# Four attention layers on eight cores: masks, length counts, feed-forward chunks, one iteration and the filler products

## The diff under test

One iteration of the recurrence less, and a filler of 176 instead of 224 columns in it. The mask product of a masked attention (layer 1's self-attention) is split: two of its four banks are done in a piece "mask" of its own, placed before the scores. The products that add the length mask come behind the score products instead of ahead of them, and only they wait for it. The length count is one instruction with an accumulated sum instead of a comparison and a reduction. Layer 3's first feed-forward product goes in four pieces of one chunk instead of two of two. The order strings are new. All counts in FILLERS are zero; the 8 fillers at the start (FIRST_FILLERS) and those of the recurrence stay.

```diff
@@ -25,13 +25,13 @@
 NS = 64
 FF = 512
 FC = FF // P
-ITERATIONS = 14
+ITERATIONS = 13
 STRETCHES = [(0, 86), (86, 171), (171, 256)]
 REDO = 5
 ROW_TILE = 32
 FILLER = 384
 FIRST_FILLERS = 8
-SCAN_FILLER = 224
+SCAN_FILLER = 176
 SCORES_BANK_COST = 0.3
 SPREAD = 32
 MASKED = -1e30
@@ -138,7 +138,7 @@
         return ["normalize l3s", "out_projection l3s", "apply out_projection l3s", "turn X1 XT",
                 "project q l3c"]
     return ["normalize l3c", "out_projection l3c", "apply out_projection l3c", "turn X2 ZT",
-            "ff1 0 l3c", "ff1 1 l3c", "ff2 l3c", "apply ff2 l3c"]
+            "ff1 0 l3c", "ff1 1 l3c", "ff1 2 l3c", "ff1 3 l3c", "ff2 l3c", "apply ff2 l3c"]
 
 
 def beside(a, s):
@@ -209,7 +209,12 @@
         self.k = count["step"]
         self.on_pe = self.what in ON_PE
 
-        self.after = self.k - (2 if self.what == "ff2" or name.startswith("ff1 1") else 1)
+        self.chunks = FC // 4 if name.endswith("l3c") else FC // 2
+        self.after = self.k - 1
+        if self.what == "ff1":
+            self.after -= int(self.args[0])
+        if self.what == "ff2":
+            self.after -= FC // self.chunks - 1
         if self.on_pe:
             count["product"] += 1
         self.product = count["product"]
@@ -636,32 +645,32 @@
...
-TENSOR_ORDER1 = (
-    "0010111s0t1s0t0v0st0vt0vv0t10st0v0t1vvt1v010011010s01tstvv1tst0v0v0ts0t00v1v1010ts1t0vv01ts10t11vt1v"
-    "1ts01vvt1s0t0vvts1t1vvtstvv1tsvtts0tvvt0vt1vv10000111100s1t1s0tvvt0t1vv1001101")
+TENSOR_ORDER1 = (
+    "1001011s01t0s0tv0vts0tv0v0t10st0v0tv1tv1v010011010s01tstv1tvst0v0v0ts0t0v01v1010ts1t0vv01ts10t11vvt1"
+    "1ts01vvtst1vva0t0st1va1vtstva1tstvavts0tvvt0vt1vv10000111100s1t1s0tvvt0t1vv1001101")
...
-TENSOR_ORDER3 = (
-    "01010s1ssts0t1vt1vt0vv01100ss1ststvtvt0vv00000")
+TENSOR_ORDER3 = (
+    "01010ss1tss0t1vt1vt0vv01100ss1ststvtvt0vv0000000")
...
 FILLERS1 = (
-    "0500016004100000000000000030000000001000000000000000242000500300000000000000000000000000000000000000"
-    "0000000000000000000000000000000000000000000000000000000000000000000000000000010000000200260002000000"
-    "000000010041152")
+    "0000000000000000000000000000000000000000000000000000000000000000000000000000000000000000000000000000"
+    "0000000000000000000000000000000000000000000000000000000000000000000000000000000000000000000000000000"
+    "0000000000000000000")
 FILLERS3 = (
-    "0000030000000000000000000010031200300000000000000061010")
+    "000000000000000000000000000000000000000000000000000000000")
@@ -940,13 +949,33 @@
                 elif fresh(sig["product_read"], st.early):
                     pe.wait_ge(sig["product_read"], st.early)
 
+            def mask_bank(s, bank):
+                pe.matmul(scores[:, bank, :].rearrange("p (v k) -> p v k", v=2), ident16[:, :],
+                          target[:, s, :].unsqueeze(1).to_broadcast([P, 2, S]), start=True, stop=False,
+                          skip_group_check=True)
+
+            def core_mask(n, m):
+
+                s = plan.lanes[n]
+                gi = plan.base[n] + m
+                steps_done({s: plan.done["load_mask", s].k})
+                if gi >= 2 and fresh(sig["max_ready"], 4 * (gi - 1)):
+
+                    pe.wait_ge(sig["max_ready"], 4 * (gi - 1))
+                for st in plan.freed[gi]:
+
+                    if st.bank in scores_banks(0):
+                        product_taken(st)
+                for bank in scores_banks(0):
+                    mask_bank(s, bank)
+
             def core_scores(n, m):
 
                 a, s = plan.jobs[n]
                 gi = plan.base[n] + m
                 placed = plan.done.get((f"project q {a.name}", 1 if a is L3S else 0)) if a.layer == "l3" else None
                 if m == 0:
-                    operands = plan.operands(n, 0)
+                    operands = plan.operands(n, 0, of_lengths=False)
                     if placed is not None:
 
                         operands[placed.lane] = placed.after
@@ -965,25 +992,31 @@
                 seen = a.seen(s)
                 masked = a.masked
                 if masked:
-                    for bank in range(LANES_BANK):
-                        pe.matmul(scores[:, bank, :].rearrange("p (v k) -> p v k", v=2), ident16[:, :],
-                                  target[:, s, :].unsqueeze(1).to_broadcast([P, 2, S]),
-                                  start=True, stop=False, skip_group_check=True)
+                    for bank in scores_banks(1):
+                        mask_bank(s, bank)
                 heads = [(2 * ((gi + w) % 2) + u, v, i, j) for w in range(plan.together) for u, v, i, j in a.group(m + w)]
                 heads.sort(key=lambda place: place[1])
-                if a.lengths is not None:
-                    for bank, v, i, j in heads:
-                        rows_of = slice(ROW_TILE * i, ROW_TILE * (i + 1))
-                        h = ROW_TILE * i + j
-                        pe.matmul(scores[:, bank, v * S:v * S + seen],
-                                  ident16[rows_of, h:h + 1].to_broadcast([ROW_TILE, P]),
-                                  length_mask[a.lengths][rows_of, 0:seen], start=(v == 0 and not masked), stop=False,
-                                  skip_group_check=True)
                 for bank, v, i, j in heads:
                     rows_of = slice(ROW_TILE * i, ROW_TILE * (i + 1))
                     last = pe.matmul(scores[:, bank, v * S:v * S + seen], queries[a, s][rows_of, j, :],
-                                     keys[a][rows_of, 0:seen], start=(v == 0 and not masked and a.lengths is None),
-                                     stop=True, skip_group_check=True)
+                                     keys[a][rows_of, 0:seen], start=(v == 0 and not masked),
+                                     stop=a.lengths is None, skip_group_check=True)
+                    if v == 1 and bank % 2 == 1 and a.lengths is None:
+                        last.then_inc(sig["scores_ready"], 1)
+                if a.lengths is None:
+                    return
+
+                if m == 0:
+                    steps_done(plan.operands(n, 0, of_lengths=True))
+                if gi == 0 and ph == 1:
+                    pe.wait_ge(consts_cast, 1)
+                for bank, v, i, j in heads:
+                    rows_of = slice(ROW_TILE * i, ROW_TILE * (i + 1))
+                    h = ROW_TILE * i + j
+                    last = pe.matmul(scores[:, bank, v * S:v * S + seen],
+                                     ident16[rows_of, h:h + 1].to_broadcast([ROW_TILE, P]),
+                                     length_mask[a.lengths][rows_of, 0:seen], start=False, stop=True,
+                                     skip_group_check=True)
                     if v == 1 and bank % 2 == 1:
                         last.then_inc(sig["scores_ready"], 1)
 
@@ -1087,13 +1120,13 @@
                 elif w == "l0_fc2":
                     last = product(0, P, hidden[:, s, 0, :], weight("l0", "fc2"))
                 elif w == "ff1":
-                    for q in range(2):
-                        f = 2 * int(st.args[0]) + q
+                    for q in range(st.chunks):
+                        f = st.chunks * int(st.args[0]) + q
                         last = product(q * P, P, weight(a.layer, "ff1")[:, f * P:(f + 1) * P], tile(feat["ZT"], s))
                 elif w == "ff2":
                     for f in range(FC):
-                        if f == FC // 2:
-                            steps_done({st.lane: st.k - 1})
+                        if f > 0 and f % st.chunks == 0:
+                            steps_done({st.lane: st.after + f // st.chunks})
                         last = product(0, P, hidden[:, s, f, :], weight(a.layer, "ff2")[:, f * P:(f + 1) * P],
                                        start=(f == 0 and not seeded), stop=(f == FC - 1))
                 elif w == "l2_in":
@@ -1582,8 +1617,8 @@
                         last = dve.tensor_copy(out, src)
                 elif w == "lengths":
 
-                    link(dve.tensor_scalar(nonzero[:, :], bank[:, 0:S], 0.0, None, ALU.not_equal))
-                    link(dve.tensor_reduce(lengths[:, :], nonzero[:, :], axis=AX.X, op=ALU.add))
+                    link(dve.tensor_scalar(nonzero[:, :], bank[:, 0:S], 0.0, 0.0, ALU.not_equal, ALU.add,
+                                           accum_out=lengths[:, :]))
                     last = dve.tensor_scalar(length_mask[a.lengths][:, :], iota, lengths[:, 0:1], MASKED,
                                              ALU.is_ge, ALU.mult)
                 elif w == "mask_keys":
```

More of the change, by code:

```diff
@@ L326, in step @@
         return t
-STREAMS = {"scores": "s", "turn": "t", "values": "v", "exp": "e", "max": "m"}
+STREAMS = {"mask": "a", "scores": "s", "turn": "t", "values": "v", "exp": "e", "max": "m"}
 def stream(piece):
@@ L457, in tensor_pieces @@
         for kind, n, m in self.order:
+            if kind == "scores" and self.jobs[n][0].masked:
+                yield "mask", n, m
```

(36 more changed lines are left out.)

## What the kernel has to compute

```python
x = _L0(x, ctx)      # causal self-attention, cross-attention, feed-forward, layer norms; 16 heads of 8, lengths-masked
x = _L1(x, ctx, tgt_mask, attn_bias, attn_2d_bias)   # masked self- and cross-attention on two streams, both with biases
# _L2: cross-attention, then a recurrence over the 256 tokens:
U = (xn @ W_in.T + b_in) @ Bmat
def step(s, u_t):
    s = jax.nn.silu(s @ A.T) + u_t
    return (s, s)
_, states = jax.lax.scan(step, jnp.zeros((batch, 64)), U.transpose(1, 0, 2))
# _L3: causal self-attention, cross-attention, then
h = jax.nn.gelu(target @ W1 + bf1, approximate=False)      # 128 -> 512
x = h @ W2 + bf2                                           # 512 -> 128
return layer_norm(x + target, g3, b3, 1e-06)
```

## Baseline

| | us |
|---|---|
| time, median of 3 runs | 201.18 (200.92 to 201.24) |
| the profiled execution's own time | 201.25 |
| its span on the slowest core | 199.5 (cores: 197.7 to 199.5) |
| TensorE busy with products | 175.0 (88%) |
| VectorE busy | 146.9 (74%) |
| ScalarE busy | 143.2 (72%) |
| fillers at L928, 88 into the bank "turned" | 21.1 |
| TensorE busy from 5 to 10 us | 4.33 of 5 |
| TensorE busy from 142 to 144 us | 1.52 of 2 |
| chain of waits: TensorE, ScalarE, VectorE, issue | 49%, 21%, 16%, 8% |

### One profiled run, no edit

The page is one execution under the profiler, slowest core; times in us unless marked ns, Lnnn a source line. Parts: engine busy times, 40 slices in busy tenths (PEclk is TensorE's granted clock), DMA queues, the critical chain, the costliest instruction groups (busy, mean ns, idle before and its releaser), DMA issues.

```text
span 199.5 us, 5330 instructions; the slowest of 8 cores (197.7 to 199.5 us)
## 1 busy us (share of the span) xinstructions
PE 175.0 (88%) x1902; PEld 122.7 (62%) x1902; DVE 146.9 (74%) x644; ACT 143.2 (72%) x517; POOL 17.1 (9%) x44
## 2 busy tenths in 40 slices
PE   7889998889789989999989987889799999979980
PEld 3456665457467756676756755458389767646750
DVE  0387897779997997898978978988450589669622
ACT  2259996069999998998889932589279779339830
POOL 8100111000111011000000123101100000100011
PEclk9999999999999999999999999999999999999997
DMA  5899989999400000000000000000000000000000
GB/s 97 244 341 230 301 274 315 345 348 352 146 0 5 0 5 0 0 3 3 0 3 3 0 3 0 2 3 0 0 5 0 0 3 0 5 0 0 3 0 25
DMA packets 3486, 15.29 MB, mean 77 GB/s; under 512 B 640, under 2 KB 2176, under 8 KB 2560
## 3 DMA queue, kind: packets, MB, share of 16 engines
q1 hardware_dynamic: 3456, 14.90, 24.3%
HBM read 14.83 MB, written 0.07 MB: 75 GB/s over the span
## 4 chain that ended last, share of the span: by engine, by line
PE 49%; ACT 21%; DVE 16%; issue 8%; DMA 2%; POOL 2%; SPq 0%; POOLq 0%; DVEq 0%
ACT probs L1312 14%; PE turned L1003 12%; PE scores L984 10%; PE mixed L1023 7%; PE chain_ps L1046 6%; ACT probs_t L1324 4%; DVE probs L1409 4%; PE scores L1046 3%; DMA w_l<-in_early 2%; PE scores L1195 2%; PE turned L1197 2%; PE scores L969 2%; POOL rstd L918 2%; DVE probs_t L1421 1%; DVE stats L1436 1%
## 5 line engine op out<-in xcount | busy, mean ns | idle before, releaser
L1312 ACT ACTIVATE probs<-probs,minus_max 128x256 f32<-128x256 f32 (+1 forms) x176 | 85.5, 491 | 17.4 <-DVE minus_max L1409 17.3
L1003 PE MATMUL turned<-ident_in,probs 128*128 128x128 f32 x336 | 49.4, 280 | 3.6 <-ACT probs L1312 1.0
L1003 PEld LDWEIGHTS turned<-ident_in,probs 128*128 128x128 f32 x336 | 36.4, 141 | 14.9 <-issue 4.4
L1312 ACT ACTIVATION_READ_ACCUMULATOR probs<-probs,minus_max 128x1 f32 x176 | 33.8, 192 | 0.0
L1324 ACT ACTIVATE probs_t<-turned 128x512 f32<-128x512 f32 (+1 forms) x52 | 28.5, 563 | 2.6 <-PE turned L1003 2.5
L1409 DVE CUSTOM_DVE_ANT_0 probs<-scores,bias 128x256 f32<-128x256 f32 x64 | 23.2, 420 | 4.0 <-PE scores L984 3.8
L918 POOL TENSOR_TENSOR rstd<-moments,minus_half 128x1 f32<-128x1 f32 x21 | 11.6, 550 | 162.4 <-DVE moments L1440 162.4
L1421 DVE COPY probs_t<-turned 128x512 f32<-128x512 f32 (+1 forms) x36 | 23.6, 669 | 1.6 <-PE turned L1003 1.5
L928 PE MATMUL turned<-filler 128*128 128x384 bf16 x88 | 21.1, 350 | 1.2 <-POOL filler L892 1.2
L1409 DVE CUSTOM_DVE_ANT_0 probs<-scores,zeros 128x256 f32<-128x256 f32 x48 | 17.5, 417 | 1.7 <-PE scores L984 1.7
L1409 DVE DVE_READ_ACCUMULATOR2_ANT minus_max<- 128x1 f32 x176 | 14.4, 82 | 0.0
(11 more groups left out here) (235 smaller groups left out, 268.3 us busy)
## 6 DMA issues: line engine op xcount, KB each, us to landing
bias<-in_bias SPq DMA_DIRECT2D x4, 2048.0 KB, 30.0
w_l<-in_w_l SPq DMA_DIRECT2D x2, 1024.0 KB, 14.0
rows<-in_rows SPq DMA_DIRECT2D x1, 1728.0 KB, 15.3
rows<-in_rows SPq DMA_DIRECT2D x1, 448.0 KB, 6.5
w_l<-in_w_l SPq DMA_DIRECT2D x1, 384.0 KB, 15.8
w_l<-in_early SPq DMA_DIRECT2D x1, 320.0 KB, 5.1
w_l<-in_early SPq DMA_DIRECT2D x1, 192.0 KB, 4.7
w<-in_w SPq DMA_DIRECT2D x1, 192.0 KB, 15.6
```

The source lines that it names most:

```text
L1003: last = pe.transpose(turned[:, half, q * S + c * P:q * S + (c + 1) * P], probs[gi % 2][:, 2 * half + q, c * P:(c + 1) * P], ident[:, :])
L1312: last = act.activation(out, out, ACT.Exp, bias=minus_max_of(a, s, m, slice(pos, pos + 1)), scale=-1.0, accum_out=sums[s][:, head(a, m, po ...
```

## Measured

| | kernel before | changed kernel |
|---|---|---|
| time, median, us | 201.15 (200.92 to 201.24) | 213.52 (212.38 to 214.63) |
| span of the profiled execution, slowest core, us | 199.5 | 212.8 |
| mean granted clock by core | 0.993 to 1.000 | 0.867 to 0.922 |

The account below looks back on a forecast made before the run. Attention was taken as bound mostly by waits through TensorE and ScalarE, the recurrence by ScalarE alone. Gains of 0.7, 0.8, 0.6, 0.3 and 0.2 sum to 2.6 us (198.6); a 0.4 us clock loss gives 199.0, 8 in 10 between 197.0 and 202.4.

Parts of the forecast that it names:

- The step that failed: TensorE without fillers, such as 5 to 10 and 142 to 144 us: clock mostly holds, small loss of 0.4 us.
- The other outcome: Clock falls to 1.2 GHz in thin stretches from 5 to after 189 us: 203.4 us; slower by over 0.2%, chance 0.18.
- Its term of 0.8 us at each of six places: Thin stretches at 1.2 GHz for some microseconds each: 4.8 us lost against a gain of 2.6.
- about twice as long: Thin stretches at 1.2 GHz: float products of 0.28 us would take about twice their time.
- One iteration less: Recurrence, ScalarE full: three activations of 0.24 us leave the path, 0.7 us gained.
- the narrower filler inside the recurrence: Recurrence: gives nothing, since ScalarE sets the pace there.
- The length count and the mask behind the scores: Two places: count rows of 0.44 and 0.39 us merge with their reduction, scores stop waiting; 0.4 us each, 0.8 us.
- The mask products: Four times in the chain, 0.86 us each: half goes ahead of the scores' wait, 0.15 us each, 0.6 us.
- The three fillers ahead of layer 3's scores: Last phase: fillers of 0.49 us ahead of the scores go, 0.3 us gained.
- the four chunks: Last feed-forward product: its split gives perhaps 0.2 us.

## Afterwards

### Why the prediction was wrong

The forecast was 199.0 us, 2.1 less than before; measured were 213.52, 12.4 more. The main cause of the outcome is TensorE's clock. Without the filler products it is granted at 1.2 instead of 2.4 GHz in several stretches, and that costs 15.6 us: the changed kernel takes 213.52 us, and 197.93 us once all 85 fillers are put back and nothing else is changed. The kernel before, with its fillers taken out and nothing else, goes from 201.18 to 216.57 us, 15.4 us.

The step that failed: "It is never idle for long there, since real products come every 0.5 to 1 us, so I expect the clock mostly to hold, with a small loss somewhere: 0.4 us." The clock did not need a long pause to fall. In the 5 us window in which it fell in layer 2 (125 to 130 us on the slowest core), TensorE was still busy 2.86 us, with no pause over 0.9 us; then it was granted 0.50 for more than ten microseconds, although it was busy 3.83 and 4.42 of 5 us in the next two windows. The kernel before could not show this, since its clock row was full in every window before the last; from that the forecast took that it would hold.

The other outcome, a clock that falls to 1.2 GHz in six thin stretches, was named in the forecast with its mechanism and nearly all its places. It was priced at 203.4 us, and "slower" as a whole had a chance of 0.18. Its term of 0.8 us at each of six places was far too small: 15.6 us are 2.6 us for each. Only that products take "about twice as long" was near: a pair of them takes 0.80 us for 0.49, sixteen score products 2.10 for 1.15. Times at which the same pieces start on the slowest core, without fillers and with all of them:

| piece | without, us | with all, us | lead | lost in this stretch |
|---|---|---|---|---|
| first scores of layer 0's cross-attention | 44.5 | 38.9 | 5.6 | 5.6 |
| first maximum with a bias, layer 1 | 71.1 | 64.3 | 6.8 | 1.2 |
| last one, end of layer 1's cores of attention | 115.6 | 108.8 | 6.8 | 0.0 |
| first scores of layer 2 | 129.8 | 123.1 | 6.7 | -0.1 |
| first activation of the recurrence | 155.0 | 144.0 | 11.0 | 4.3 |
| last one of its first two banks | 165.9 | 152.6 | 13.3 | 2.3 |
| store of the output | 210.1 | 192.8 | 17.3 | 4.0 |

The spans of these two executions differ by more (17.0 us) than the medians (15.6). The dense stretch from 71 to 116 us, where the kernel before has no fillers, loses nothing. On that core a low stretch behind the start lasts five to fifteen microseconds, and once it has begun in a thin part it also slows the dense products behind it: in layer 2 sixteen score products took 2.10 us, for 1.15 with the full clock. Put back alone, the 17 fillers of the start bring 3.0 us and the 27 between layer 1 and the recurrence 5.2 us, where the table gives 6.6 us to the stretch from layer 2's first scores to the end of the recurrence. By subtraction 7.4 us of the 15.6 are left for the other 41; they weren't tried alone, so it isn't shown that the parts simply add up.

The fillers act through the work in the array, not through the flow of instructions. With 77 of them in place but 16 columns wide instead of 384, the kernel took 215.89 us, and with the same 77 at full width 199.77.

The gains were forecast nearly right, somewhat too small. Their sum was 2.6 us at an unchanged clock, 2.3 of it from other things than the fillers; with all fillers put back the rest of the change brings 3.1 us (197.93 against 201.05, ratio 0.9844, 0.9830 to 0.9858). By term, from the slowest core of one execution each:

- One iteration less, forecast 0.7 us, and nothing for the narrower filler inside the recurrence. The recurrence's activations shrink from 9.7 to 8.6 us, 1.1 us. Per iteration they take 0.75 us before (9.7 over 13 steps from one iteration to the next) and 0.72 after (8.6 over 12): the iteration is as forecast, and the narrower filler (or what else differs there) goes with some 0.4 us over the whole. It was not tried alone.
- The length count and the mask behind the scores, forecast 0.4 us at each of two places: from the start of the count to the first maximum behind it there are 2.2 us for 2.6 at the first place and 2.1 for 2.6 at the second. The first maximum of layer 0's cross-attention starts 0.9 us earlier (40.3 for 41.2). So this term came true, though the new order may have a part in it that no run separates.
- The mask products, forecast 0.6 us: between the first and the last maximum with a bias in layer 1 the lead over the kernel before grows from 1.0 to 1.9 us, so they gave 0.9 at most.
- The three fillers ahead of layer 3's scores, forecast to give 0.3 us (their row's 0.49 us is for the three together), are put back in the kernel of 197.93 us, so that term isn't in its 3.1 us; taking them out alone was not tried. Neither were the four chunks alone, forecast 0.2 us: from the end of the recurrence to the store, where they lie, it is 40.2 us for 40.5.

### What to carry to other kernels

A filler product that nobody reads is not waste until the clock has been seen without it: here 20 us of such products bought 15.6 us of time. A full clock in the trace of a kernel with fillers says nothing of what it would be without them; before taking them out, look at how thin the real work is under them, and price a fall by the whole stretch up to the recovery, the dense products behind it included. When only some fillers can be kept, keep those where the real work is thin: a kernel that lacked ten of them at two places in layer 2, and had two too many near 38 us, took 1.84 us more than the one with all at their places.

### What the runs showed of the hardware

- The clock fell with TensorE still at work more than half of the time (3.13 of the 5 us before the fall near 129.2 us, 3.86 before one near 40.4) and no pause over 0.9 us there, and it came back within the dense products behind (granted 0.50 at 135 to 140 us, 0.72 at 140 to 145, 0.97 at 145 to 150, on the slowest core).
- Filler products of 16 columns, 77 of them at the places of the wide ones, don't hold it: the kernel took 215.89 us for 199.77 with the wide ones, and its clock row is nearly that of the kernel without any.
- It starts low. The first eight fillers of 384 columns take 2.74 us together in the kernel before, six of them near 9 us take 1.14. The Trainium skill says of it, in "TensorE: Matmul & The Clock Gate", Part 1 on the clock gate, that "the default state is throttled, and activity releases the throttle". This case agrees with both halves. The kernel before has five more fillers near 5 us, and there the pair of products near 7 us takes 0.49 us on all eight cores. In the changed kernel, without them, it takes 0.79 us on four cores; on the other four it takes 0.49 and the clock falls within 5 us. So the same thin start came out in two ways in one execution, and with 17 fillers put back there it came out full on all eight.
- The clock column of a profile counted a core as full until its first recorded change. On the slowest core of the changed kernel it says 1.00 from 5 to 20 us, where a pair of products took 0.80 us for 0.49; so the mean clocks of such cores, 0.892 on this one, are too high. The durations of a product of known shape are the check.
